# Query softmax of twelve chunks done head by head on ScalarE, with bias and accumulated sum

## What was changed

For the last four chunks of the first batch and all eight of the second, VectorE no longer subtracts the maximum: it makes a bias of 8 numbers per token from it. ScalarE exponentiates each head's 64 columns by an instruction of its own, with that bias and with the sum accumulated, so that VectorE's sum of these chunks is left out.

```diff
+def by_head(b, t):
+    return b > 0 or t >= CHUNKS // 2
...
+        q_bias = sb("q_bias", [P, 2, HEADS])
...
             def q_high(b, t):
                 bank = chunk_banks(t)[0]
                 wait(act, q_shift, b, t + 1)
-                nc.scalar.activation(bank, bank, ACT.Exp, scale=un_scale(Q_PART)).then_inc(q_exp.sem, 1)
+                if by_head(b, t):
+                    for h in range(HEADS):
+                        s = slice(h * HD, h * HD + HD)
+                        last = nc.scalar.activation(bank[:, s], bank[:, s], ACT.Exp, bias=q_bias[:, t % 2, h:h + 1],
+                                                    scale=un_scale(Q_PART), accum_out=q_sum[:, t % 2, h:h + 1])
+                    last.then_inc(q_exp.sem, 1)
+                else:
+                    nc.scalar.activation(bank, bank, ACT.Exp, scale=un_scale(Q_PART)).then_inc(q_exp.sem, 1)
...
                 wait(dve, q_maxed, b, t + 1)
-                tt(bank, bank, spread(q_max[:, t % 2, :]), ALU.subtract).then_inc(q_shift.sem, 1)
+                if by_head(b, t):
+                    nc.vector.tensor_scalar(q_bias[:, t % 2, :], q_max[:, t % 2, :], un_scale(Q_PART), -1.0, ALU.mult,
+                                            ALU.mult).then_inc(q_shift.sem, 1)
+                else:
+                    tt(bank, bank, spread(q_max[:, t % 2, :]), ALU.subtract).then_inc(q_shift.sem, 1)
 
             def v_chunk(b, t):
                 q_bank, v_bank = chunk_banks(t)
                 wait(dve, eq_hi_r, b, t + 1)
-                nc.vector.reduce_sum(q_sum[:, t % 2, :], heads(q_bank), AX.X).then_inc(q_summed.sem, 1)
-                wait(dve, q_summed, b, t + 1)
+                if not by_head(b, t):
+                    nc.vector.reduce_sum(q_sum[:, t % 2, :], heads(q_bank), AX.X).then_inc(q_summed.sem, 1)
+                    wait(dve, q_summed, b, t + 1)
                 nc.vector.reciprocal(q_inv[:, t % 2, :], q_sum[:, t % 2, :]).then_inc(q_inved.sem, 1)
```

## What the kernel has to compute

```python
x_flat = x.reshape(b, c, n)                       # b=16, c=512, n=1024, 8 heads of 64
qkv = jnp.einsum('dc,bcn->bdn', w_qkv, x_flat)
q, k, v = jnp.split(qkv, 3, axis=1)               # each reshaped to (b, 8, 64, n)
k = jax.nn.softmax(k, axis=-1)
q = jax.nn.softmax(q, axis=-2)
qv = jnp.einsum('bhct,bhdt->bhcd', q, v)
out = jnp.einsum('bhcd,bhdn->bhcn', qv, k)
...                                               # projection, residual
x = x + _L0_conv_ref(_ln_c(x), L0_conv_w_qkv, L0_conv_w_proj, L0_conv_b_proj)
t = _to_tokens(x)
t = t + _L0_ffn_ref(_ln_t(t), L0_ffn_fc1_w, L0_ffn_fc1_b, L0_ffn_fc2_w, L0_ffn_fc2_b)
```

## The kernel as it stood

| | before |
|---|---|
| time, median of 3 runs | 328.91 us (328.4 to 329.0) |
| profiled execution, its own time | 328.52 us |
| its span, slowest core | 326.7 us |
| TensorE busy (matmul) | 304.7 us, 93% |
| VectorE busy | 230.9 us, 71% |
| ScalarE busy | 171.1 us, 52% |
| GpSimd busy | 164.2 us, 50% |
| chain that ended last | TensorE 58%, VectorE 23%, ScalarE 11% |

### Its profile

The page is one execution under the profiler, slowest core; times in us unless marked ns, Lnnn a source line. Parts: engine busy times, 40 slices in busy tenths (PEclk is TensorE's granted clock), DMA queues, the critical chain, the costliest instruction groups (busy, mean ns, idle before and its releaser), DMA issues.

```text
span 326.7 us, 3944 instructions; the slowest of 8 cores (324.2 to 326.7 us)
## 1 busy us (share of the span) xinstructions
PE 304.7 (93%) x1484; PEld 199.0 (61%) x1484; DVE 230.9 (71%) x301; ACT 171.1 (52%) x247; POOL 164.2 (50%) x101
## 2 busy tenths in 40 slices
PE   5898999999999999969899697999999999999992
PEld 5764454554547874534444343678888778788871
DVE  0499896996187895898988896879547589632235
ACT  1379766247565501352624259582649969444430
POOL 1014849878970007454547468807604645992000
PEclk9799999999999999997999799999999999999999
DMA  6999600000000057040312000330000000043006
GB/s 151 284 331 311 219 4 1 2 0 0 2 0 0 8 169 211 0 131 2 126 36 95 0 0 3 128 128 2 0 0 0 3 0 0 2 127 129 1 2 257
DMA packets 10259, 23.41 MB, mean 72 GB/s; under 512 B 1024, under 2 KB 3200, under 8 KB 9856
## 3 DMA queue, kind: packets, MB, share of 16 engines
q1 hardware_dynamic: 10240, 23.15, 22.3%
HBM read 18.96 MB, written 4.19 MB: 71 GB/s over the span
## 4 chain that ended last, share of the span: by engine, by line
PE 58%; DVE 23%; ACT 11%; issue 3%; DMA 2%; POOL 1%; DVEq 1%; ACTq 0%
PE ring L97 16%; PE ring L99 16%; PE ring L98 16%; DVE w L978 7%; DMA tokens<-in_x 2%; ACT e_tmp L651 2%; PE norm_bank L1304 2%; PE qv_bank L99 2%; PE qv_bank L97 2%; PE qv_bank L98 2%; DVE centred L887 1%; DVE k_max L930 1%; DVE tokens L909 1%; DVE vn L960 1%; DVE wq_lo L882 1%
## 5 line engine op out<-in xcount | busy, mean ns | idle before, releaser
L97 PE MATMUL ring<-wq_hi,xn_hi 128*128 128x512 f16 x120 | 46.1, 384 | 0.8 <-DVE wq_lo L882 0.5
L99 PE MATMUL ring<-wq_hi,xn_lo 128*128 128x512 f16 x120 | 46.2, 385 | 0.0
L98 PE MATMUL ring<-wq_lo,xn_hi 128*128 128x512 f16 x120 | 46.2, 385 | 0.0
L1039 DVE TENSOR_TENSOR h_lo<-ring,h_hi 128x512 fp32r<-128x512 f32 x32 | 21.8, 689 | 33.3 <-PE qv_bank L99 20.9
L717 ACT ACTIVATE ring<-ring,fc1b 128x512 f32<-128x512 f32 x32 | 21.1, 659 | 34.0 <-PE ring L99 33.8
L448 POOL TENSOR_TENSOR vn_lo<-vn,vn_hi 128x512 f16<-128x512 f32 x16 | 19.4, 1213 | 34.5 <-ACT vn_hi L581 34.5
L666 ACT ACTIVATE ring<-ring,weight_scales 128x512 f32<-128x512 f32 x16 | 10.5, 657 | 44.3 <-DVE ring L946 44.3
L978 DVE SCALAR_TENSOR_TENSOR w<-fc_staged,interp_taps,w 128x512 f32<-128x512 f32 x24 | 29.2, 1216 | 5.9 <-ACT w L581 5.3
L97 PE MATMUL ring<-ek_hi,mt 128*128 128x512 f32 x64 | 25.4, 397 | 0.6 <-DVE ek_lo L999 0.6
L97 PE MATMUL ring<-xn_hi,wq_hi 128*128 128x512 f16 x64 | 24.7, 386 | 0.6 <-ACT e_tmp L651 0.6
L99 PE MATMUL ring<-ek_hi,mt 128*128 128x512 f32 x64 | 24.9, 390 | 0.0
(11 more groups left out here) (211 smaller groups left out, 782.6 us busy)
## 6 DMA issues: line engine op xcount, KB each, us to landing
fc_staged<-in_fc_rows SPq DMA_DIRECT2D x8, 1024.0 KB, 6.0
out_dram<-tokens SPq DMA_DIRECT2D x8, 512.0 KB, 3.3
tokens<-in_x SPq DMA_DIRECT2D x4, 512.0 KB, 12.9
tokens<-in_x SPq DMA_DIRECT2D x1, 2048.0 KB, 19.0
w<-in_fc_t SPq DMA_DIRECT2D x1, 2048.0 KB, 8.5
staged<-in_wqkv_t SPq DMA_DIRECT2D x2, 512.0 KB, 8.7
staged_v<-in_wqkv_t SPq DMA_DIRECT2D x1, 1024.0 KB, 12.4
staged<-in_wqkv_t SPq DMA_DIRECT2D x1, 1024.0 KB, 16.2
```

Of the source, the lines that this page charges most:

```text
L97: nc.tensor.matmul(out, a_hi, b_hi, start=start, stop=False, skip_group_check=skip)
L98: nc.tensor.matmul(out, a_hi, b_lo, start=False, stop=False, skip_group_check=skip)
L99: return nc.tensor.matmul(out, a_lo, b_hi, start=False, stop=stop, skip_group_check=skip)
L1039: tt(h_lo[:, i % RING, :], hbank[i % RING], h_hi[:, i % RING, :].bitcast(F32), ALU.subtract).then_inc(h_lo_r.sem, 1)
```

## Timing with the edit

The edit cost 2.7% of the run time.

The change made the kernel slower: 337.85 us (337.43 to 338.75) against 328.96 us, a ratio of 1.0266 (95% interval 1.0243 to 1.0289). The profiled execution took 337.54 us, with a span of 335.8 us on its slowest core; the mean span of a core over the four executions is 334.5 us. In four of the six experiments most executions, and in two of them all, had cores at a granted clock near 0.90 or lower, so kernels are compared by the mean span of the cores above 0.955, for which the kernel before has 325.8 us (50 spans, standard deviation 1.0 us).

The account below looks back on a forecast made before the run. The prediction took a VectorE-ScalarE loop in the second batch's query chunks as the bound. Its terms +3.9 (chunks 1, 6, 7), +2.6 (pairs) and -0.6 (last chunk) made about +5.9 us: 334.8 us, between 330.5 and 340.5.

Parts of the forecast that it names:

- a loop between VectorE and ScalarE: Second batch's query chunks: waits run through VectorE's maximum, shift, sum, scaled value, then ScalarE's copies and first tap.
- What bounds the stage: Second batch's query chunks: neither TensorE nor one busy engine sets the pace; VectorE's tap gather waits on ScalarE's first tap.
- What was saved: VectorE, each changed chunk: shift (0.70 us) and sum (0.60 us) are removed.
- The size of the exponentials: ScalarE: 64-column exponential 0.33 us, accumulator read 0.19 us, a pair about 0.36 us, a chunk 2.9 us instead of 0.56.
- The bias operation: VectorE: the added 128x8 operation, put at 0.2 us.
- The pairs of chunks 2-3 and 4-5: Second batch: one exponential on the path behind the squares, a little of the other; about +1.3 us each, +2.6.
- the three chunks in which a gather follows directly: Second batch, chunks 1, 6, 7: shift to copied value from 2.9 to 4.2 us, +1.3 each, +3.9.
- the end gave back: Second batch, last chunk: its removed sum gives back 0.6 us.
- The first batch: First batch's changed chunks: TensorE is full, so nothing was counted.
- The way to the other side: ScalarE streams eight pairs at about 0.2 us each, 1.6 us a chunk; about 326 us; chance of faster 0.13.

## Afterwards

### Why the prediction was right on the direction and low on the size

The prediction said 334.8 us, slower, by a loop between VectorE and ScalarE in the second batch; 337.85 us were measured against 328.96 us before, 3 us above the prediction and inside its range. Some runs are told below by the mean span of a core, which was 325.8 us for the kernel before and 334.5 us after the change. The chunk stage is the time from chunk 1's maximum in the second batch to the first key maximum.

- **What bounds the stage: right.** It said that VectorE's tap gather waits for a first tap which ScalarE makes behind the chunk's exponential, so that a longer exponential lengthens the loop though ScalarE is idle half the time. This wait is the main cause of the result. The gather's waits for the tap rose from 5.3 to 22.5 us in five waits, and the chunk stage from 60.5 to 69.2 us; the key stage behind it stayed at 25.9. With the change in the five chunks that have a tap alone the kernel took 337.96 us, the whole loss; in the three other chunks of that batch alone core spans were 326.1 us, in the first batch alone 326.0 us, both as before (325.8). With the tap moved ahead of the exponentials, all eight still done, core spans fell from 334.5 to 322.6 us, below the 325.8 us of the kernel before. With the tap moved ahead in the kernel before as well they were 319.8 us, so without the wait the difference between the two ways is about 3 us instead of 8.7.
- **What was saved: right.** It counted 0.70 us of shift and 0.60 us of sum a chunk as saved, and expected little to come of it. VectorE's busy time fell by 11.1 us, and its idle time ahead of the gathers rose from 5.9 to 23.1 us. Only behind the last gather did the sum come back on the chain: -0.73 us, predicted -0.6.
- **The size of the exponentials: a term that was too small.** It put a pair of exponential and accumulator read at 0.36 us and a chunk at 2.9 us. Starts follow at 0.38 to 0.40 us, and a chunk takes 3.23 us up to the copy. Its own terms give less than it wrote: 0.33 + 0.19 us with an overlap of 0.1 us off each is 0.32 us a pair and 2.6 us a chunk. The slip went towards the measured value, so that part of the closeness is luck. The estimate took a 64-column exponential at 0.33 us, from rows with one operand read from memory, the scale or the bias; with both it took 0.385 us. The Trainium skill, page "ScalarE: Activation LUTs", section "What ACT_TABLE_LOAD costs", gives a fixed part, a price per column, a cost for each operand that is a pointer, and an overlap of about 93 ns with the next; an estimate by it is 0.186 + 2 x 0.093 + 64 x 0.83 ns = 0.42 us long and 0.33 us from start to start. The trace has both about a tenth shorter: 0.385 us long, and 0.29 us from start to start in the changed kernel with the sums put back on VectorE. Set against that run, the reads add 0.75 us a chunk.
- **The bias operation: too small on two paths.** It stood at 0.2 us. It takes 0.23 us alone, but 0.50 and 0.53 us on the chain in chunks 1 and 7, where GpSimd was at work. In chunk 7 this miss (0.3 us) and that of the exponentials (0.3 us) make up the whole of it: +1.99 us where +1.3 was predicted.
- **The pairs of chunks 2-3 and 4-5**, where VectorE centres tokens before the gather. The prediction had +1.3 us each, by one exponential on the path and a little of the other; +1.9 us were measured. On the chain after, both chunks' exponentials appear: with ScalarE's copies behind it, the first one outlasts VectorE's centring. Summed over the stage, the three chunks in which a gather follows directly cost 5.65 us (predicted 3.9), the pairs 3.82 (2.6), and the end gave back 0.73 (0.6).
- **The first batch: right.** It counted nothing there, TensorE being full. With the change there alone core spans were 326.0 us against 325.8.
- **The way to the other side** was that ScalarE streams the pairs at 0.2 us each. It does not: even without reads they follow at 0.29 us.

What stays open: with the taps ahead in both, the new way is still 2.8 us slower (core spans 322.6 against 319.8 us). That rest does not lie where the loss did: the chunk stage is then no longer than in the kernel before with taps ahead, but the key stage takes 29.7 to 29.8 us instead of 25.9. By the traces TensorE comes to it with more work left, having idled 4.2 to 5.0 us in the chunk stage instead of 2.4 to 2.5, mostly waiting for GpSimd's sum; a smaller part may be the exponentials of chunk 6, which delay the last tap and the last scaled value. Neither was isolated by a run.

### What to carry to other kernels

An engine's idle time says nothing about whether more work on it is free: look for what another engine waits for behind that work in its queue. Here moving 1.3 us a chunk from a busy VectorE to a half idle ScalarE cost 9 us, because VectorE waited for a 0.6 us tap queued behind it; without that wait the move cost about 3 us. The order within a queue mattered more than the move: with the tap ahead, the kernel before took 323.62 instead of 329.99 us. Splitting one instruction of 512 columns into eight of 64, each with a bias, pays the start eight times: 2.48 us against 0.56.

### What the runs showed of the hardware

**An operation of 8 columns on VectorE took up to 2.23 us.** The bias operation (128x8, from SBUF to SBUF) took between 0.23 and 1.69 us on the slowest core after the change, and up to 2.23 us with the sums put back on VectorE. In the changed kernel with the first taps moved ahead of the exponentials it took 0.70 us in the mean on core 6. VectorE and GpSimd there (start, length):

```profile
163.60 2.34 POOL L419 TENSOR_TENSOR pair_sum<-centred 128x1024 f32<-128x1024 f32 x1
...
164.37 1.60 DVE L959 TENSOR_SCALAR q_bias<-q_max,weight_scales 128x8 f32<-128x8 f32 x1
165.89 0.19 DVE L970 RECIPROCAL q_inv<-q_sum 128x8 f32<-128x8 f32 x1
```

The bias operation ended at 165.97, 0.03 us after GpSimd's addition (165.94). In chunk 7 after the change it did the same, 0.51 us long, ending at 185.46 where GpSimd's operation ended at 185.43. Over the runs with the change, on the cores above 0.955, all 171 bias operations longer than 0.3 us (of 294) ended within 0.06 us of the end of a GpSimd operation that had begun before them. A reciprocal of the same shape was not held: in the kernel before, one took 0.20 us at 146.22 while a GpSimd operation ran from 145.84 to 147.11. The gather's steps vary too: in the kernel before one took 0.75 us with nothing of GpSimd beside it, and 1.07 or 2.73 us where it began beside a GpSimd operation, ending about 0.55 us after that operation; the 24 of them took 29.2 us, and 22.0 us in the changed kernel with the taps ahead. The Trainium skill, page "GPSIMD Engine Reference", section "Specifications", says that GpSimd shares SBUF interfaces with VectorE and contends with its two-port modes and with instructions of two SBUF inputs. The gather's steps, with two inputs in SBUF, agree; in which mode the bias operation ran, no run here shows.

**An accumulator read costs less than its record.** It is 0.19 to 0.25 us long, but adds only (3.23 - 2.48) / 8 = 0.09 us to each exponential.
